# One activation table set, and a different order of ScalarE's work in each slot of an attention kernel

## The diff under test

A line ahead of ScalarE's program names one table set, which has both the exponential and the logarithm. In each slot of the attention stage ScalarE takes the copy of v (where the slot has one) and the row exponentials of the next unit, with the logarithm that follows them, ahead of the exponentials of the transposed scores. The other items keep their order. No other engine's program is changed.

```diff
@@ -1337,6 +1337,7 @@
 
         @block.scalar
         def _(act):
+            act.preload_act_table_set("natural_log_exp_and_others")
             act.wait_ge(c_t, 1)
             act.activation(c_e[:, :], ps_pv[:, 0:B * KT], ACT.Exp, scale=-1.0).then_inc(c_ex, 1)
 
@@ -1527,14 +1528,14 @@
                         pv_out(2 * u - 1)
                     if i == 5:
                         pv_out(2 * u)
+                    if (u, i) in V_AT:
+                        copy_v(*V_AT[u, i])
+                    row_exps(u + 1, i)
                     softmax_exp(u, i)
                     if u == 2 * G - 3 and i in (0, 4):
                         load_next_hT(i // 4)
-                    if (u, i) in V_AT:
-                        copy_v(*V_AT[u, i])
                     if (u, i) in VT_AT:
                         copy_vT(*VT_AT[u, i])
-                    row_exps(u + 1, i)
                     if i == L1_SLOT:
                         round_m(u, 1)
                     if i == L0_SLOT and u + 1 < PAIRS:
```

## What the kernel has to compute

```python
mod = (_silu(L0_c) @ L0_wmod).reshape(L0_c.shape[0], 6, 1, -1)
sa, ca, ga, sb, cb, gb = (mod[:, 0], mod[:, 1], mod[:, 2], mod[:, 3], mod[:, 4], mod[:, 5])
h = _layernorm(x, axis=-1) * (1 + ca) + sa
x = x + ga * attn(h)        # ga, gb kept at least 0.25 from zero
h = _layernorm(x, axis=-1) * (1 + cb) + sb
x = x + gb * ffn(h)
# attn: 32 heads of 32, s = 1024
q, k, v = h @ wq, h @ wk, h @ wv;  q, k = rotary(q), rotary(k)
scores = jnp.einsum('bqhd,bkhd->bhqk', q, k) / sqrt(32)
scores = jnp.where(causal, scores, finfo.min)
out = jnp.einsum('bhqk,bkhd->bqhd', softmax(scores), v).reshape(b, s, d) @ wo
```

## Where the time went without the edit

| | |
|---|---|
| time, median of 3 | 1989.39 us (1989.1 to 1995.7) |
| profiled execution: time, span | 1989.97 us, 1988.2 us |
| TensorE matmul busy | 1708.6 us, 86% |
| ScalarE busy | 1154.9 us, 58% |
| VectorE busy | 1005.4 us, 51% |
| GpSimd busy | 611.9 us, 31% |
| mean granted TensorE clock | 0.915 |

### Profiler output for the unedited kernel

The page is one execution under the profiler, slowest core; times in us unless marked ns, Lnnn a source line. Parts: engine busy times, 40 slices in busy tenths (PEclk is TensorE's granted clock), DMA queues, the critical chain, the costliest instruction groups (busy, mean ns, idle before and its releaser), DMA issues. The chain is left out here.

```text
span 1988.2 us, 29839 instructions
## 1 busy us (share of the span) xinstructions
PE 1708.6 (86%) x9459; PEld 1222.5 (61%) x9459; DVE 1005.4 (51%) x3248; ACT 1154.9 (58%) x2496; POOL 611.9 (31%) x483
## 2 busy tenths in 40 slices
PE   3676898889888897988988889898858999999997
PEld 0244665666565564665666666565536788888885
DVE  1544554555565464545646556556533455444443
ACT  1325778888887887768778778787774111110110
POOL 1432423324242230422313224133031243333432
PEclk8787999998998997999999999999758999999998
DMA  9732223343432227122232232321253211111111
GB/s 320 254 101 69 48 71 91 85 127 91 107 105 70 70 67 244 46 65 68 65 77 65 49 83 57 73 61 42 74 128 103 104 43 55 64 64 64 42 53 43
DMA packets 170787, 174.53 MB, mean 88 GB/s; under 512 B 20898, under 2 KB 120562, under 8 KB 170644
## 3 DMA queue, kind: packets, MB, share of 16 engines
q1 hardware_dynamic: 166484, 164.42, 29.7%
q10 hardware_dynamic: 4160, 8.39, 1.2%
HBM read 96.68 MB, written 25.21 MB: 61 GB/s over the span
## 5 line engine op out<-in xcount | busy, mean ns | idle before, releaser
L1471 ACT ACTIVATE probsT<-ps_s 128x512 f32<-128x512 f32 (+2 forms) x640 | 326.7, 552 | 246.8 <-PE ps_s L1229 231.6
L1656 DVE CUSTOM_DVE_ANT_0 rows_sb<-ps_t,mask 128x512 f32<-128x512 f32 (+3 forms) x512 | 296.8, 587 | 212.5 <-PE ps_t L1197 193.2
L1435 ACT ACTIVATE rows_sb<-rows_sb,bias_m 128x640 f32<-128x640 f32 (+7 forms) x512 | 394.6, 774 | 10.0 <-DVE bias_m L1674 9.9
L1197 PE MATMUL ps_t<-stk 96*128 96x512 f32 (+3 forms) x768 | 287.0, 379 | 81.4 <-ACT v_all L1423 40.6
L1229 PE MATMUL ps_s<-stk 98*128 98x512 f32 (+3 forms) x768 | 260.5, 412 | 61.2 <-ACT probsT L1471 51.7
L1197 PEld LDWEIGHTS ps_t<-stk 96*128 96x128 f32 x768 | 157.8, 206 | 149.8 <-ACT v_all L1423 54.6
L1229 PEld LDWEIGHTS ps_s<-stk 98*128 98x128 f32 x768 | 144.0, 209 | 171.0 <-ACT probsT L1471 76.6
L1697 DVE TENSOR_TENSOR ps_s<-ps_s,mask_t 128x128 f32<-128x128 f32 (+1 forms) x384 | 123.0, 341 | 206.1 <-PE ps_s L1229 204.7
L1254 PE MATMUL ps_pv<-probsT,v_all 128*32 128x256 f32 (+1 forms) x2816 | 197.1, 376 | 1.0 <-ACT probsT L1471 1.0
L1656 DVE CUSTOM_DVE_ANT_0 rows_sb<-ps_t,mask,smax_part 128x128 f32<-128x128 f32 (+3 forms) x256 | 140.9, 550 | 82.1 <-PE ps_t L1197 56.3
L1821 POOL TENSOR_TENSOR rope_b<-rope_b,rope_sin 128x512 f32<-128x512 f32 x64 | 82.3, 1286 | 302.8 <-DVE rope_b L1641 302.8
(11 more groups left out here) (193 smaller groups left out, 3254.2 us busy)
## 6 DMA issues: line engine op xcount, KB each, us to landing
stk<-rot SPq DMA_DIRECT2D x384, 128.0 KB, 2.4
probsT<-in_L_wmod_dram SPq DMA_DIRECT2D x5, 2048.0 KB, 9.9
wm_one<-in_L_wmod_dram SPq DMA_DIRECT2D x5, 2048.0 KB, 8.9
w_raw<-in_L_attn_wq_dram SPq DMA_DIRECT2D x16, 512.0 KB, 4.1
w_raw<-in_L_attn_wk_dram SPq DMA_DIRECT2D x16, 512.0 KB, 4.5
w_raw<-in_L_attn_wv_dram SPq DMA_DIRECT2D x16, 512.0 KB, 4.1
attn_scratch<-attn_sb SPq DMA_DIRECT2D x128, 64.0 KB, 3.1
a_raw<-attn_scratch SPq DMA_DIRECT2D x16, 512.0 KB, 5.0
```

The source lines that it names most:

```text
L1197: pe.matmul(bank[:, 0:c1 - c0], stk[0:3 * HD, u % 2, 0, qt // 4, h, qt % 4 * P:(qt % 4 + 1) * P], stk[0:3 * HD, u % 2, 1, part, h, 0:c1 - ...
L1435: act.activation(row, row, ACT.Exp, bias=bias_m[:, qt, h:h + 1], scale=SCALE, accum_out=sums[:, qt // 4, h, qt % 4:qt % 4 + 1]).then_inc(s ...
L1471: act.activation(probsT[:, w % 4, hs[0]:hs[-1] + 1, 0:n], s_bank[(NS * u + k) % 3][:, 0:len(hs) * n].rearrange("p (h n) -> p h n", h=len(hs)),
L1656: dve.tensor_tensor_reduce(rows_sb[:, to, at + c0:at + c1], bank[:, 0:n], mask[:, BANK - n:BANK] if last else mask[:, 0:1].broadcast_to([P ...
```

## Measured

New time over old: 0.9151, so faster.

The changed kernel takes 1820.14 us (median of 4, 1816.63 to 1828.48) against 1989.24 us: ratio 0.9151, 95% interval 0.9114 to 0.9189, or 169 us less. 1874 us was forecast, in a range of 1815 to 1935.

The account below looks back on a forecast made before the run. TensorE was taken to bound the kernel from 320 to 1500 us, with ScalarE deciding when it may go on. 1989 us minus 75 (three waits), 10 (m_rows) and 30 (clock) gave about 1874 us, range 1815 to 1935.

Parts of the forecast that it names:

- The wait for probsT: TensorE's 49.4 us waiting for probsT, 320 to 1500 us: 25 off for table loads, 10 back for work now ahead.
- the 163 us of loads: On ScalarE, 127 table loads of 1.28 us vanish; the gain is only TensorE idle time that ended on ScalarE.
- the copy of v would lose its wait: The copy into v_all now precedes the exponentials of the transposed scores; most of TensorE's 37.9 us wait should go.
- the clock, taken as 30 us: Over 1180 us, a clock lower by 0.09 costs about 100 us of matmul time; a third, 30 us, returns.
- 85 us less idle time: TensorE's shorter waits from 320 to 1500 us: about 75 us from three waits plus some 10 for m_rows.
- the wait under smax: TensorE's 28.9 us wait, really for m_col, loses 25 as the logarithm comes one load and one softmax exponential earlier.
- The waits for m_rows: TensorE's waits for m_rows, outside the rows read for the forecast, get shorter and add some 10 us of gain.
- The rival that did not come: Diagonal slots become a serial loop, TensorE waiting 0.7 us more in each: 174 us, ending about 2048 us; slower 0.06.

## Afterwards

### Why the prediction was right in its direction, and where its sum was off

The kernel is bound by TensorE in the attention stage, where ScalarE stands between TensorE and its next buffers: its exponentials of the transposed scores (probsT) free the score banks, its copy of v (v_all) frees a bank of ps_t, and its row exponentials and logarithm, with VectorE's maxima (smax, smax_part) and m_col, give the statistics for the next unit (m_rows). The change has two parts: one named table set in place of 127 table loads of 1.28 us on ScalarE, and in each slot the copy of v and the row exponentials ahead of the exponentials of the transposed scores. It was forecast to save 115 us and saved 169 (1989.2 to 1820.1 us). The time lies in the stated range of 1815 to 1935 us, but only 5 us above its lower end, and in part by luck: the loads alone gave more than the whole forecast.

**The main cause is the table loads.** With the one set named and the order left as it was, the kernel took 1846.9 us, 144 us less. With 64 loads of that set put back into that kernel, one behind or one ahead of each logarithm, it took 1920.2 and 1918.1 us, so 1.15 and 1.11 us for each load (73.3 and 71.2 us over 64); the whole 127 cost 144 over 127, or 1.13 us each. That is near the 1.28 us that a load lasts, but it is not the load's time passed on whole. In the stage the loads' going took 83.4 us off TensorE's idle time (181.0 to 97.6), 0.66 us for each load, and 57.3 us off its busy time (1145.2 to 1087.9), 0.45 us for each. So about half of a load was hidden, and slower matmuls made up for most of that. That half came through, although ScalarE was busy for only 1040 of the stage's 1326 us and waited over 200 us for scores: its idle time did not lie where many of the loads stood. The wait for probsT shows it (51.7 us over the stage before, 3.0 with the loads gone and the order kept), and so does one slot before the change:

```profile
724.88 1.28 ACT L1442 ACT_TABLE_LOAD   x1
...
726.17 0.21 ACT L1442 ACTIVATE logs<-sums 128x8 f32<-128x8 f32 x1
726.29 0.35 ACT L1479 COPY attn_sb<-ps_pv 128x256 f32<-128x256 f32 x1
...
726.66 1.28 ACT L1471 ACT_TABLE_LOAD   x1
...
727.96 1.09 ACT L1471 ACTIVATE probsT<-ps_s 128x512 f32<-128x512 f32 x2
...
728.61 0.50 PE L1229 MATMUL ps_s<-stk 98*128 98x512 f32 x1 [1.07 <-ACT probsT L1471]
```

From the first load to the exponentials pass 3.08 us, 2.57 of them loads; TensorE runs out of its three score banks and idles 1.07 us. The prediction began with the remark that the 163 us of loads were not the gain, and then gave them only part of two waits. That the loads' sum is not itself the gain holds, but the weight that the loads were given was too small.

**The order gave the rest, and only one half of it did.** With the set named, the copy of v put first and the row exponentials left late, the kernel took 1806.1 us, 41 us less than with the set alone (20.0 us of it less idle time of TensorE in the stage, 16.0 less busy time). Moving the row exponentials first as well, which is the whole change, costs 14 us of that, and with the copy of v put back behind the exponentials of the transposed scores the changed kernel took 1877.5 us, 57 us more. The order without the table set took 2015.8 us, 25 us more than the kernel before. That the copy of v would lose its wait was right: 37.9 us fell to 2.7 in the stretch that was read. Part of this was not the order's: with the loads alone gone, that wait over the stage had already fallen from 40.6 to 29.4 us. What the copy's place is worth with the loads still there was not measured.

**The step that was mis-sized: the clock, taken as 30 us, gave about 50.** In the stage TensorE's busy time for the same matmuls fell by 67.4 us, from 1145.2 to 1077.8 us, the granted clock rising from 0.91 to 0.95. Not all of this is the clock's. The clock's part can be estimated as busy time times the missing share of the clock: 1145.2 times 0.09 is 103 us before, 1077.8 times 0.05 is 54 us after. Summed over stretches of 2 us, each with its own clock, it is 100.7 and 48.2 us, so 52.5 us came back. The prediction held that about 100 us were lost to the lower clock, which agrees, and that a third would come back if low stretches follow gaps; half did. The other 14.9 us of shorter busy time had no term in the sum, and what made them stays open. Of the 54 us that the forecast fell short, the clock makes 22.5, this other busy time 14.9 and the idle time (100.3 us against 85) 15.3. The stretch of 8 us from which the clock was read shows idle time and a low clock together, but not which came first. That low stretches can follow gaps is borne out by slices of 4 us in the kernel before (columns: window, length, busy us of PE, PEld, DVE, ACT, POOL, granted clock, DMA share, GB/s):

```profile
580.00:584.00 4.00, 1.89 (x19) 1.03 (x17) 0.63 (x5) 3.96 (x6) 2.54 (x3) 0.96 0.52 115
584.00:588.00 4.00, 3.56 (x9) 2.68 (x10) 1.87 (x9) 3.78 (x12) 0.35 (x1) 0.50 0.39 85
588.00:592.00 4.00, 3.51 (x14) 2.76 (x13) 2.20 (x7) 1.53 (x5) 0.74 (x2) 0.69 0.73 208
```

TensorE idles 2.11 us (4.00 minus 1.89) while ScalarE is busy for 3.96 us, and then the clock is at its lower level (0.50 is 1.2 GHz, 1.00 is 2.4). In the 198 slices from 184 to 976 us the clock fell from 0.9 or more to below 0.75 twelve times, and TensorE had idled 1.76 us on average in the slice ahead, against 0.31 us ahead of the 131 slices that stayed high. A gap does not always bring a fall: ahead of 19 of those 131 TensorE had idled 1 us or more. Below 0.75 were 30 slices before the change and 12 of as many after it. Over the eight kernels, less idle time goes with less time lost to the lower clock, but at no fixed rate (stage figures are of one profiled execution each; that of the load behind each logarithm took 1928.9 us, 8.7 above its median):

| kernel | time, us | TensorE idle in the stage, us | TensorE busy in the stage, us | lost to the lower clock, us |
|---|---|---|---|---|
| copy of v first, set named | 1806.1 | 77.6 | 1071.9 | 45.3 |
| the whole change | 1820.1 | 80.7 | 1077.8 | 48.2 |
| set named alone | 1846.9 | 97.6 | 1087.9 | 59.0 |
| row exponentials first, copy of v late, set named | 1877.5 | 124.5 | 1095.1 | 61.3 |
| set named alone, a load ahead of each logarithm | 1918.1 | 146.6 | 1111.5 | 77.8 |
| set named alone, a load behind each logarithm | 1920.2 | 143.8 | 1124.4 | 84.1 |
| before | 1989.2 | 181.0 | 1145.2 | 100.7 |
| order alone | 2015.8 | 187.9 | 1171.9 | 134.7 |

From before to the fastest kernel 103.4 us less idle time came with 73.3 us less busy time, 55.4 of them the clock's. Single steps differ widely: from the set alone to the kernel with the row exponentials first and the copy of v late, 26.9 us more idle time came with 7.2 us more busy time; from before to the order alone, 6.9 us with 26.7 us. So the idle time's sum alone does not set what the clock costs; which gaps count more stays open.

**The waits.** The forecast of 85 us less idle time against 100.3 measured was near, but made of the wrong parts. From 320 to 1500 us the wait under smax fell by 22.0 us (forecast 25). It was said to be really a wait for m_col, which needs the logarithm; one load put ahead of each logarithm, against one behind it, raised this wait from 5.5 to 27.7 us, which bears that out. But the earlier place of the logarithm had no part in the gain, since with the loads alone gone the wait was already down to 5.7 us over the stage. The wait for probsT fell by 45.7 us where 15 net was forecast: it was held that only half of it came from the loads, and that row exponentials in front would cost 10. In fact the loads' going alone took it from 51.7 to 3.0 us over the stage, and with the whole change it was 4.0. The waits for m_rows were to shrink by 10 us and grew by 8.1 (14.9 to 23.0); with the set named alone they grew too, from 17.0 to 24.3 us over the stage against 24.8 with the whole change, so with the loads gone the order has no part in it. With the order alone and the loads in place they were 37.7 us. Why they grow stays open.

**The rival that did not come.** The other side was that in the diagonal slots the row exponentials ahead of probsT would make a serial loop of 0.7 us more in each, 174 us. TensorE's wait for probsT over the stage is 4.0 us in the changed kernel and 4.4 us with the row exponentials behind, so the score banks did not become the limit. A small part of it came with the loads in place: in the new order without the set that wait was 74.2 us against 51.7 before, and the kernel took 2015.8 us.

**Why the row exponentials gain nothing by going first.** ScalarE's idle time ahead of the transposed scores looked like a place to fill. It turned into 228 us of waiting ahead of the row exponentials, nearly all for the bias from VectorE. What in detail makes the 14 us that their new place costs stays open: the stage differs by 9.0 us, 5.9 of them busy time, and no single wait carries it.

**The price of a load.** The trace gives 1283 ns for every load, and in the slot above the logarithm starts 0.01 us after its load ends. The Trainium skill, ScalarE: Activation LUTs, section What ACT_TABLE_LOAD costs, states the same 1283 ns and adds about 1380 ns of drain for each switch, 2.66 us in all. The load's own time agrees; the drain does not show here: ahead of the load at 709.34 us the instruction before it ends at 709.32, and a load was worth 1.13 us of the kernel's time, not 2.66.

```profile
709.13 0.19 ACT L1435 ACTIVATION_READ_ACCUMULATOR rows_sb<-rows_sb,bias_m 128x1 f32 x1
709.34 1.28 ACT L1442 ACT_TABLE_LOAD   x1
710.63 0.21 ACT L1442 ACTIVATE logs<-sums 128x8 f32<-128x8 f32 x1
```

### What to carry to other kernels

Look for table loads that alternate in the list of instruction groups, and name one set that has all the functions: here each load of 1.28 us cost the kernel 1.13 us although ScalarE was busy for only 78% of the stage, about 0.66 us as idle time of TensorE and 0.45 us as longer matmul time. When a wait is removed or added, count the stage's idle and busy time and not the one wait's row: a load on either side of the logarithm moved 22 us between rows and left the time the same. Try moving ahead only the item that another engine waits for (here the copy of v, 41 us), with work whose own input comes late left behind: here the row exponentials in front, which then waited for their bias, cost 14 us.

### What the runs showed of the hardware

- Less idle time on TensorE came with less matmul time for the same matmuls: from the kernel before to the fastest one 103.4 us less idle time and 73.3 us less busy time in the stage, an estimated 55.4 us of it from the clock. Between single kernels the rate went from 0.3 to 3.9 us of busy time for each microsecond of idle time, so it is no fixed price.
- Twelve falls of the granted clock came after an average of 1.76 us of idle time in the slice of 4 us ahead, which is little to see in a page; after 19 other slices with 1 us or more of idle time it stayed high.
- Without a named set, exponentials and logarithms took turns with two loads for each logarithm, 127 in all in these two places, though one set holds both functions. The Trainium skill, ScalarE: Activation LUTs, section Table sets: the hidden batching unit, says that one set has the exponential and the logarithm; with it named, the list of groups has none of these 127 loads, which agrees.
